# A recommendation tower on one core: the late gram four samples at a time, another order of steps, and warm-up moved to the front

**Profile.** How to read it: one execution, slowest core, us unless ns; L and a number is a source line. 1 busy time by engine, 2 the same in 40 slices (tenths; PEclk the granted TensorE clock), 3 DMA queues, 4 the chain that set the end, 5 groups by cost and what they waited for, 6 DMA issues and landing times.

```text
span 123.4 us, 2759 instructions
## 1 busy us (share of the span) xinstructions
PE 110.9 (90%) x1147; PEld 77.1 (62%) x1152; DVE 54.6 (44%) x136; ACT 45.0 (36%) x93; POOL 72.6 (59%) x76
## 2 busy tenths in 40 slices
PE   6999999999978999988996999599549998898983
PEld 1234345545434455448994999499549997862981
DVE  1599958995949094004673030444300147010011
ACT  4799705042334051427662232145202327011021
POOL 0788788887778877777787878787877400000000
PEclk9999999999999999999999999999976999955899
DMA  3993499371626211212144512122432100200000
GB/s 82 347 373 135 135 419 368 104 230 47 215 57 198 61 45 52 62 43 64 48 89 113 119 44 69 43 61 50 96 82 56 50 5 0 39 26 17 0 0 1
DMA packets 7040, 12.48 MB, mean 101 GB/s; under 512 B 2086, under 2 KB 4458, under 8 KB 6900
## 3 DMA queue, kind: packets, MB, share of 16 engines
q1 hardware_dynamic: 4580, 7.49, 19.2%
q0 software_dynamic: 2304, 4.72, 13.9%
q10 hardware_dynamic: 144, 0.10, 0.4%
HBM read 11.42 MB, written 0.00 MB: 92 GB/s over the span
## 4 chain that ended last, share of the span: by engine, by line
PE 76%; DMA 7%; DVE 5%; SPq 5%; issue 3%; ACT 2%; ACTq 0%; DVEq 0%
PE hot_ps L352 34%; PE h_ps L430 13%; PE gram_ps L392 9%; DMA pair<-gram_sb 5%; SPq L257 5%; PE hot_ps L460 5%; PE turn_ps L368 4%; PE gram_ps L405 4%; PE hot_ps L478 2%; DVE gram_sb L271 2%; DMA h_sb<-ids_pick 2%; DVE one_hot L604 2%; PE h_ps L420 1%; PE gram_ps L490 1%; PE hot_ps L495 1%
## 5 line engine op out<-in xcount | busy, mean ns | idle before, releaser
L330 POOL DMA_INDIRECT rows<-tbl,ids_sb x72 | 72.3, 1005 | 24.5 <-issue 21.6
L352 PE MATMUL hot_ps<-one_hot,rest 128*128 128x512 bf16 x126 | 28.8, 379 | 0.2
L352 PEld LDWEIGHTS hot_ps<-one_hot,rest 128*128 128x128 bf16 x128 | 12.6, 98 | 15.4 <-issue 0.5
L430 PE MATMUL h_ps<-pair,w1p 110*128 110x128 f32 (+3 forms) x128 | 17.2, 298 | 4.0 <-DMA pair<-gram_sb 4.0
L430 PEld LDWEIGHTS h_ps<-pair,w1p 110*128 110x128 f32 (+3 forms) x128 | 16.9, 215 | 4.8 <-issue 4.7
L604 DVE TENSOR_SCALAR one_hot<-hot_ids_f 128x512 bf16<-128x512 f16 x64 | 14.8, 302 | 9.4 <-PE hot_ps L352 8.0
L534 ACT COPY vec<-hot_ps 128x512 f32<-128x512 f32 x8 | 8.5, 1062 | 28.6 <-PE hot_ps L352 28.6
L271 DVE COPY gram_sb<-gram_ps 26x208 f32<-26x208 f32 (+1 forms) x32 | 11.7, 364 | 15.9 <-PE gram_ps L392 14.2
L392 PE MATMUL gram_ps<-vec 128*64 128x52 f32 (+1 forms) x512 | 16.5, 225 | 1.3 <-issue 1.3
L392 PEld LDWEIGHTS gram_ps<-vec 128*64 128x64 f32 x512 | 15.8, 138 | 2.3 <-issue 1.7
L352 PE MATMUL hot_ps<-one_hot,table 128*128 128x512 bf16 x62 | 16.3, 410 | 0.1
(11 more groups left out here) (35 smaller groups left out, 52.5 us busy)
## 6 DMA issues: line engine op xcount, KB each, us to landing
table<-tbl SPq DMA_DIRECT2D x8, 512.0 KB, 3.8
rows<-tbl,ids_sb POOLq DMA_INDIRECT x72, 2.8
w1p<-w_pairs SPq DMA_DIRECT2D x1, 1024.0 KB, 6.4
w1d<-w_dense SPq DMA_DIRECT2D x1, 512.0 KB, 7.6
w_sb<-w SPq DMA_DIRECT2D x1, 512.0 KB
dense_sb<-dense_t SPq DMA_DIRECT2D x1, 256.0 KB, 6.8
pair<-gram_sb SPq DMA_DIRECT2D x4, 55.0 KB
pair<-gram_sb SPq DMA_DIRECT2D x4, 52.0 KB
```

The lines of the kernel that those rows point to most:

```text
L330: pool.indirect_dma_start(rows[:, t % ROWS_RING, n, :], None, tables[n], bass.IndirectOffsetOnAxis(ids_sb[:, t, n:n + 1].bitcast(U32), 0), ...
L352: mm = pe.matmul(hot_ps[:, i % 2, :], high[:, c, :], one_hot[:, i % 2, c, :], start=(n == 0 and c == 0), stop=(n == 2 and c == HOT_CHUNKS ...
L430: return pe.matmul(h1_tile(m), w1p[0:used, c, m * P:(m + 1) * P], pair[0:used, t % 2, c, :], start=False, stop=(c == CHUNKS - 1), skip_gro ...
```

**Timings so far.**

| | before |
|---|---|
| time, median of 3 runs | 123.88 us (123.29 to 124.71) |
| time of the profiled execution | 125.26 us |
| its span in the profile | 123.4 us |
| PE busy (matmul) | 110.9 us, 90%, 1147 matmuls |
| PE weight load | 77.1 us, 62% |
| DVE, ACT busy | 54.6 us, 45.0 us |
| POOL busy (gathers) | 72.6 us, 76 instructions |
| share of PE in the chain that ended last | 76% |
| mean granted clock of TensorE | 0.959 |
| slices (3.09 us each) with a granted clock under 0.9 | 0.7 and 0.6 from 89.5 to 95.6 us; 0.5 and 0.5 from 108.0 to 114.1 us; 0.8 in the slice behind |

**Reference program.**

```python
e = jnp.stack([tbl_0[ids[:, 0]], ..., tbl_25[ids[:, 25]]], axis=1)   # 512 x 26 x 128, float32
sd = jnp.einsum('bfd,bd->bf', e, dense)
ss = jnp.einsum('bfd,bgd->bfg', e, e)
z = jnp.concatenate([dense, sd, ss[:, iu, ju]], axis=1)              # iu, ju: pairs of 26, k=1
h = jnp.concatenate([z, dense], axis=1)
h = jnp.maximum(h @ W_top1 + b_top1, 0.0)    # W_top1 607 x 512
h = jnp.maximum(h @ W_top2 + b_top2, 0.0)    # W_top2 512 x 256
y = h @ W_top3                               # W_top3 256 x 1
```

**Change tried.** The late gram takes four samples a matmul: 32 matmuls with 128 weight columns and 16 columns streamed, where there were 64 with 64 and 8. The list of steps is reordered: gram 2 stands ahead of the first layer of tile 1, turns of tile 2 ahead of the first layer of tile 0, `mlp3` for the first tiles ahead of the first layer of tile 2, and `mlp2` of tile 2 behind the late gram. The first output product covers tiles 0 and 1 instead of 0 to 2, the last one tiles 2 and 3. Every first layer goes through its first three chunks one by one as their pairs arrive, as only tile 3 did. The four warm-up matmuls behind the late gram go; one is added at the start and four ("fill") inside the first hot table, between its first eight matmuls and the rest. The first turn waits for six casts of ids, not eight.

```diff
-FIRST_WARM_UP, LAST_WARM_UP = 4, 4
+FIRST_WARM_UP, FILL = 5, 4
-RESULTS = [(0, TILES - 1), (TILES - 1, TILES)]
+RESULTS = [(0, TILES - 2), (TILES - 2, TILES)]
...
-    ("gram", 0), ("gram", 1), ("dense", 0), ("turn", 2, 0), ("turn", 2, 1), ("mlp1", 0), ("turn", 2, 2),
-    ("mlp2", 0), ("dense", 1), ("mlp1", 1), ("turn", 2, 3), ("turn", 2, 4), ("turn", 2, 5), ("gram", 2),
-    ("mlp2", 1), ("dense", 2), ("turn", 3, 0), ("turn", 3, 1), ("mlp1", 2), ("turn", 3, 2), ("mlp2", 2),
+    ("gram", 0), ("gram", 1), ("dense", 0), ("turn", 2, 0), ("turn", 2, 1), ("turn", 2, 2), ("mlp1", 0),
+    ("turn", 2, 3), ("turn", 2, 4), ("mlp2", 0), ("turn", 2, 5), ("dense", 1), ("gram", 2), ("mlp1", 1),
+    ("turn", 3, 0), ("mlp2", 1), ("dense", 2), ("turn", 3, 1), ("mlp3", 0), ("mlp1", 2), ("turn", 3, 2),
     ("turn", 3, 3), ("dense", 3), ("gram", 3), ("turn", 3, 4), ("turn", 3, 5), ("early_pairs",), ("late_gram",),
-    ("mlp3", 0), ("warm",), ("mlp1", 3), ("mlp2", 3), ("mlp3", 1),
+    ("mlp2", 2), ("mlp1", 3), ("mlp2", 3), ("mlp3", 1),
...
+            def warm_up(n):
+                for _ in range(n):
+                    pe.matmul(hot_ps[:, 1, :], warm[:, 0:P], warm[:, :], start=True, stop=True)
...
                 for n in range(3):
+                    if n == 1 and i == 0:
+                        warm_up(FILL)
...
-                    pe.wait_ge(ids_cast, N_HOT)
+                    pe.wait_ge(ids_cast, FIRST_SPREADS)
...
-                for g in range(P // 4):
-                    for half in range(2):
-                        at = gram_first(TILES - 1, 0, half) + 2 * g
-                        mm = pe.matmul(gram_ps[2 * QUAD * half:2 * QUAD * (half + 1), gram_slot(TILES, 0),
-                                               g * 2 * LATE:(g + 1) * 2 * LATE],
-                                       vec[:, at:at + 2, :].rearrange("d b s -> d (b s)"),
-                                       vec[:, at:at + 2, 1 + EARLY:SLOTS], start=True, stop=True)
+                for g in range(P // QUADS):
+                    at = (TILES - 1) * P + g * QUADS
+                    mm = pe.matmul(gram_ps[:, gram_slot(TILES, 0), g * QUADS * LATE:(g + 1) * QUADS * LATE],
+                                   vec[:, at:at + QUADS, :].rearrange("d b s -> d (b s)"),
+                                   vec[:, at:at + QUADS, 1 + EARLY:SLOTS], start=True, stop=True)
...
-                alone = CHUNKS - 1 if t == TILES - 1 else 0
-                for c in range(alone):
+                for c in range(CHUNKS - 1):
                     pairs_moved(pe, t, c)
                     for m in range(H1_TILES):
                         add(m, c)
-                for c in range(alone, CHUNKS):
-                    pairs_moved(pe, t, c)
+                pairs_moved(pe, t, CHUNKS - 1)
                 for m in range(H1_TILES):
-                    for c in range(alone, CHUNKS):
-                        mm = add(m, c)
+                    mm = add(m, CHUNKS - 1)
```

More of the change, by code:

```diff
@@ L274, in late_gram_copy @@
         def late_gram_copy(copy, j):
[L276 to L280, removed]
+            src = gram_ps[QUAD * j:QUAD * j + SIDE, gram_slot(TILES, 0), :]
+            src = src.rearrange("f (g r) -> f r g", r=QUADS * LATE)[:, j * LATE:(j + 1) * LATE, :]
+            return copy(gram_sb[:, (TILES - 1) % 2, EARLY:SIDE, :].rearrange("f r (g b) -> f r g b", b=QUADS)[:, :, :, j], src)
         def high_half(x):
@@ L491, in spread @@
                           ).then_inc(ids_spread, 1)
[L493 to L498, removed]
             def early_pairs():
@@ L508, in _ @@
             steps = {"hot": hot, "spread": spread, "turn": turn, "gram": gram, "early_pairs": early_pairs,
-                     "late_gram": late_gram, "dense": dense, "mlp1": mlp1, "mlp2": mlp2, "mlp3": mlp3,
-                     "warm": keep_warm}
+                     "late_gram": late_gram, "dense": dense, "mlp1": mlp1, "mlp2": mlp2, "mlp3": mlp3}
             for name, *args in ORDER:
@@ L560, in late_gram @@
                 last.then_inc(act_pairs, 1)
-            def keep_warm():
-                pass
             def mlp1(t):
```

**After the run.** Slower: a run takes 3.4% more time than it did.

| | before | after |
|---|---|---|
| time, median of 4 runs | 124.29 us (123.29 to 126.78) | 128.28 us (127.79 to 132.16) |
| ratio to before | | 1.0336, 95% interval 1.0233 to 1.0438 |
| time of the profiled execution | 125.26 us | 127.79 us |
| its span | 123.4 us | 125.2 us |

The changed kernel is slower by 3.4%. The profiled execution of before was a long one for that kernel and that of after its shortest, so the two profiles differ by 1.8 us of span only; that part can be accounted for line by line.

A forecast was written before the change was run, and what follows sets the result against it. Matrix engine and stream of gathers were taken to bound the kernel from 56 us on. 123.9 - 3.8 (earlier start) - 0.8 (late gram) - 2.5 (behind it) + 1.0 (clock) + 0.3 (final product) = 118.1; predicted 118.0 us, range 115.8 to 121.0.

The forecast's parts named there:

- The step that failed: Late gram: half the instructions, each loading twice the weight columns, estimated at 3.8 us instead of 4.60, 0.8 less.
- the slower case that the prediction named: 48th gather's wait lowers the clock, first layers at half speed, fill paid in full, late gram not shrinking: about 125 us.
- the clock fall behind the narrow matmuls: Behind the late gram: its narrow matmuls may still lower the clock, as they precede the half-speed slices; 1 us back.
- The late gram was to start 3.8 us earlier: Late gram's start: moves from 105.3 to about 101.5 us.
- The stall of 2.94 us before the third tile's first layer: Before the late gram: most of this stall and the layer's slow run, 5.44 us against 3.81, comes back, 4.6 us.
- The turn for the 48th gather: Ahead of tile 0's first layer: gather starts near 66.4 us, lands near 69.2; that layer started at 67.61 before.
- The fill: First hot table: four fill matmuls cost 0.9 us, mostly absorbed by the wait for gathers.
- The last turn of before: Last turn, after the last gather: could run near 100 us, where it ran at about 104.4.
- The stretch behind the late gram: After the late gram: output product and warm-up leave, a second layer enters, the late pairs' transfer binds; 2.5 us off.
- the wider last product: End of the kernel: the final output product over 256 columns costs 0.3 us.

The follow-up runs named there:

- the run of 256 instructions: The changed kernel with a late gram of one sample a matmul, walking round four quarters of 32 columns: 123.12 us median, 0.9815 of before.

**Why the prediction was wrong.**

**The main cause.** The late gram of four samples a matmul took 9.62 us, where the two-sample one took 4.60 us. Put back alone in the changed kernel, the two-sample late gram takes 3.99 us, and the kernel comes to 120.57 us, 0.959 of before; put alone into the kernel before, the four-sample one takes 9.65 us, and the kernel comes to 131.96 us, 1.06 of before. This one part turns a gain into the loss.

**The step that failed.** The prediction said that the late gram would halve its instructions, each loading twice the weight columns, and take 3.8 us instead of 4.60. It was the term that was mis-sized, with the wrong sign. It puts a 128-column instruction at 0.06 us (3.8 us over 64), 1.65 times the 0.036 us of a 64-column one (4.60 us over 128). The runs show 0.108 us at full clock. Even the slower case that the prediction named, about 125 us, had a late gram that did not shrink, and none had one that grew.

The old instructions were cheap because neighbours used different halves of the array's columns: with the same 64-column matmuls in the old order, but the halves one after the other, an instruction took 55 ns instead of 29, and the late gram 10.00 us. A full-width instruction takes both halves, so nothing is left to run beside it; that it is the weight loads that run side by side, and not the writes to different output partitions, fits the prices but was not shown apart. The profile before the change had a price to warn with: the first layer's instructions of 128 weight columns took 3.81 us over 32, 0.119 us each. They stream 128 columns too, so the row does not say how much of that is the load, but 0.06 was half of it.

Two statements of the Trainium skill bear on this, and the traces agree with both. "TensorEngine Tiling (Array Packing)", Key Properties, says that different tiles can execute weight loads and matmuls in parallel: here 29 against 55 ns. "TensorE: Matmul & The Clock Gate", section LDWEIGHTS, prices a load in ns as its columns divided by 1.2, which is about 107 ns for 128: here 108 ns an instruction. An estimate by that section of the Trainium skill, 64 loads of 107 ns, would have been 6.8 us for the late gram.

**The second half of the loss is the clock.** At 108 ns the 64 instructions would take 6.9 us, 2.3 more than before; they took 9.62, because the granted clock fell to 0.5, the lower of its two levels, in the midst of the gram. The prediction had the clock fall behind the narrow matmuls and gave it 1 us; with twice as long a gram, the fall came inside it. The kernel before has the same fall near the end of its late gram. That the narrow stream takes part in it is shown for the two-sample gram: with 16 columns streamed instead of 8 the clock stayed at 1.00, and the kernel went from 0.957 to 0.942 of before on the same chip. The four-sample gram streams 16 columns a matmul already, more slowly, and its clock fell; what would keep it there was not tried.

**What held.** The late gram was to start 3.8 us earlier, at about 101.5 us; it started at 102.15 in the changed kernel and at 100.70 with the two-sample gram. The stall of 2.94 us before the third tile's first layer and that layer's 5.44 us were to go; that layer ran at once and in 3.84 us. The turn for the 48th gather was to wait in exchange, until near 69.2 us; it waited 2.50 us, until 70.57, because the gather started at 67.00 us, not 66.4, and its rows landed 3.5 us later, not 2.8. The prediction booked this as a cost of the new place of the turn; with the turn put behind the first layer again, and the two-sample gram, the kernel took 122.56 us, 0.988 of before, which is more than with the turn ahead (0.959). The fill was to be absorbed by this wait; without it the changed kernel comes to 1.028 of before, with it to 1.034, the same within the intervals. (The last turn of before, which the prediction puts near 104.4 us, stands in the profile from 103.87 to 104.53; the terms go by the late gram's start and not by it.)

The stretch behind the late gram was to give 2.5 us less 1.0 for the clock and 0.3 for the wider last product, 1.2 in all. In the changed kernel it gave nothing (13.4 us after 13.5), as the second layer now behind the gram ran at half clock, 3.60 us and not about 1.8; with the two-sample gram it went from 13.5 us to 117.2 - 104.69 = 12.5, so 1.0.

With the failed term at nothing the prediction's sum is 118.9 us, 0.960 of the 123.9 that it starts from. The new order with the two-sample gram measured 0.959 and 0.957 of before (120.57 and 120.54 us, in sets of runs in which before was slower too). Part of this match is luck: the two-sample gram itself also took 0.6 us less than before, 3.99 us, which that sum does not have.

**What to carry to other kernels.**

Fewer, wider matmuls are not cheaper where weight loads set the pace (PEld, the weight loads, busy all the time, few columns streamed): price the load by its columns, and look whether neighbouring instructions write different halves of the output partitions, since here alternating halves cost half as much for a column. When a change has several parts, cost the one whose instruction shape is new by a row with as many weight columns, not by halving a count. A matmul that waits for its weights can stream more columns for nothing, here 16 instead of 8, and here the clock stayed at full behind it.

**What the runs showed of the hardware.**

- Two halves alternating halve the price of a weight column; four quarters do not lower it further (29 ns for 64 columns, 15 ns for 32), and a hole of 2.38 us opened in the run of 256 instructions, whose cause was not found.
- With the matrix engine busy throughout, 128 instructions of 29 ns that stream 8 columns were followed by half clock (0.54), and 128 that stream 16 were not (1.00). In the 64 instructions of 108 ns that stream 16 the clock fell to 0.50 before they ended.
- Waits of 3.63, 3.70 and 3.85 us for gathers, with the matrix engine idle, were followed by a first layer of 5.36, 5.37 and 4.84 us; six waits of 1.42 to 2.79 us by one of 3.74. In the old order, waits of 2.80 to 3.12 us before the third tile's first layer were followed by 5.44 to 6.96 us.
